# Two-layer attention block: later loads of the fifth and sixth group, and contractions filled up with zero rows

**Profiler page.** How to read it: one execution, slowest core, us unless ns; L and a number is a source line. 1 busy time by engine, 2 the same in 40 slices (tenths; PEclk the granted TensorE clock), 3 DMA queues, 4 the chain that set the end, 5 groups by cost and what they waited for, 6 DMA issues and landing times.

```text
span 763.4 us, 10780 instructions
## 1 busy us (share of the span) xinstructions
PE 649.0 (85%) x3933; PEld 288.3 (38%) x3933; DVE 423.1 (55%) x1079; ACT 339.3 (44%) x641; POOL 154.6 (20%) x201
## 2 busy tenths in 40 slices
PE   4589897776918989977889998999999999979994
PEld 2234343233302232332333333344453445436663
DVE  3687976756403466457788686875547510322313
ACT  4234462343313333434667575655545554433330
POOL 3723031424210112331402020311001001011000
PEclk9879897888565575757999698999999998589998
DMA  5763020010020000200201101010000000000000
GB/s 157 178 224 105 10 76 1 22 42 1 21 83 2 0 1 2 83 1 1 85 9 35 32 14 43 2 28 17 1 2 15 1 3 0 15 1 0 1 15 14
DMA packets 27846, 25.63 MB, mean 34 GB/s; under 512 B 7378, under 2 KB 24402, under 8 KB 27539
## 3 DMA queue, kind: packets, MB, share of 16 engines
q1 hardware_dynamic: 27410, 24.17, 10.9%
q0 software_dynamic: 384, 0.79, 0.4%
HBM read 17.30 MB, written 7.34 MB: 32 GB/s over the span
## 4 chain that ended last, share of the span: by engine, by line
PE 65%; DVE 18%; ACT 5%; issue 4%; SPq 3%; POOL 3%; DMA 2%; DVEq 0%; POOLq 0%; ACTq 0%
PE ps L910 14%; PE ps L893 11%; PE ps L986 9%; PE ps L1042 8%; DVE mparts L1275 8%; PE ps L870 8%; PE ps L975 3%; ACT pr L1062 3%; PE ps L969 3%; SPq L616 2%; PE ps L950 2%; PE ps L921 2%; PE ps L865 1%; PE ps L984 1%; DVE rstd L1213 1%
## 5 line engine op out<-in xcount | busy, mean ns | idle before, releaser
L1062 ACT ACTIVATE pr<-ps 128x512 f32<-128x512 f32 (+1 forms) x480 | 253.9, 555 | 313.1 <-PE ps L893 311.3
L1275 DVE TENSOR_REDUCE mparts<-ps 128x1 f32<-128x512 f32 (+1 forms) x480 | 284.0, 631 | 183.4 <-PE ps L870 182.1
L893 PE MATMUL ps<-qs,ks 51*128 51x512 bf16 (+7 forms) x576 | 175.9, 369 | 38.0 <-DMA qs<-nparts 22.3
L870 PE MATMUL ps<-ks,qs 48*128 48x512 bf16 (+7 forms) x576 | 172.9, 369 | 7.8 <-DVE mparts L1275 7.5
L910 PE MATMUL ps<-pr,vs 128*32 128x512 f32 (+3 forms) x1152 | 147.1, 588 | 0.0
L768 POOL TENSOR_SCALAR_AFFINE_SELECT pr<-pr 128x512 f32<-128x512 f32 x96 | 60.8, 634 | 375.9 <-ACT pr L1062 375.7
L893 PEld LDWEIGHTS ps<-qs,ks 51*128 51x128 bf16 (+1 forms) x576 | 47.4, 100 | 204.1 <-ACT pr L1062 106.0
L986 PE MATMUL ps<-w,work 128*128 128x128 f32 x512 | 76.9, 295 | 0.0
L1042 PE MATMUL ps<-feat,w 128*128 128x512 f32 x128 | 68.6, 646 | 2.7 <-DVE att L1177 2.1
L870 PEld LDWEIGHTS ps<-ks,qs 48*128 48x128 bf16 (+1 forms) x576 | 55.5, 106 | 34.5 <-DVE mparts L1275 17.8
L1124 ACT ACTIVATE work<-ps,b 128x512 f32<-128x512 f32 x64 | 43.8, 687 | 50.1 <-PE ps L1042 49.5
(11 more groups left out here) (131 smaller groups left out, 524.1 us busy)
## 6 DMA issues: line engine op xcount, KB each, us to landing
qs<-scr0q SPq DMA_DIRECT2D x48, 64.0 KB, 2.3
qs<-scr1q SPq DMA_DIRECT2D x84, 32.0 KB
ks<-scr1k SPq DMA_DIRECT2D x84, 32.0 KB
ks<-scr0k SPq DMA_DIRECT2D x36, 64.0 KB, 2.3
scr0q<-parts SPq DMA_DIRECT2D x4, 384.0 KB, 2.7
scr0k<-parts SPq DMA_DIRECT2D x4, 384.0 KB, 3.3
scr1q<-parts SPq DMA_DIRECT2D x4, 384.0 KB, 2.5
scr1k<-parts SPq DMA_DIRECT2D x4, 384.0 KB, 2.6
```

What stands on the lines that cost most here:

```text
L870: last = pe.matmul(bank[:, h, :], queries(F, 0, h0 + h, i * P, P), keys(F, 0, h0 + h, 512 * c, w), start=not diagonal, stop=True, skip_gro ...
L893: last = pe.matmul(to[:, h, :], keys(F, 3, h0 + h, j * P, P), queries(F, 3, h0 + h, qb * 512 + lo, n), start=True, stop=True)
L1062: act.activation(pr[:, st % PSLOTS, h0:h0 + nh, 0:STEPS[st][3]], scores_at(F, v), ACT.Exp, scale=GROUPS[F][0].scale).then_inc(exped, 1)
L1275: dve.tensor_reduce(mparts[:, F % SLOTS, h0:h0 + nh, i, c], maxes_at(F, u), AX_X, ALU.max).then_inc(taken, 1)
```

**Old kernel.**

- median of 3 runs: 764.11 us (761.58 to 764.96)
- the profiled execution: 765.25 us, span 763.4 us
- TensorE matmul: 649.0 us busy (85%)
- VectorE: 423.1 us (55%)
- ScalarE: 339.3 us (44%)
- GpSimd: 154.6 us (20%)
- granted TensorE clock, mean: 0.837
- idle before L893 until rows landed: 22.3 us in four waits
- GpSimd idle ahead of its first loads: 11.51 us, from 4.9 to 16.4 us
- GpSimd memset, 128x2048 f32: 1.80 us
- GpSimd memset of three rows of ones, 3x4096 bf16: 3.51 us

**Reference program.**

```python
# layer 0: 8 heads of 16, causal, with a rank-one term per head
scores = einsum('bhqd,bhkd->bhqk', q, k) * 0.25 + head_scales * q_proj * k_proj
x = layernorm(x + (softmax(causal(scores)) @ v) @ w_out)
# layer 1: 16 heads of 8, keys and values from a latent of 64, rope on q and k
h = rmsnorm(x, norm1); latent = layernorm(h @ Wdkv.T) * ln_g + ln_b
q, k, v = rope(h @ Wq.T), rope(latent @ Wuk.T), latent @ Wuv.T
x = x + (softmax(causal(q @ k.T / sqrt(8))) @ v) @ Wo.T
# one of 4 experts for each token
h = rmsnorm(x, norm2); e = argmax(h @ gate.T + gate_b)
x = layernorm(x + relu(h @ W1[e].T + b1[e]) @ W2[e].T + b2[e])
```

**Change tried.** The schedule gives the loads of group 4 (second half) and group 5, in counting from one the fifth and the sixth, positions 2.92 and 3.02 instead of 2.82 for both; the first half of group 4 goes from 2.15 to 2.16. The rows of group 3 lie between 2.82 and 2.92. Beside that, the maxima rows move to the last three of the 128 partitions (or of the 64 of a half), the ones in the keys' buffer are written over 32 partitions, the queries' buffer gets zeros there, and each contraction takes all rows up to there: the first pass 125 or 61 rows, the second 128 or 64. The latent and its two weights are filled from 64 to 128 rows. Memsets write two bfloat16 values as one float32. The memsets for slots 0 and 1 stand ahead of everything.

```diff
+TWO_ONES = struct.unpack("<f", b"\x80\x3f\x80\x3f")[0]
+MAXIMA = 3
-    out += [(-1.005 + 0.7 * F, ("pads", F)) for F in range(SLOTS)]
+    out += [(-1.99, ("pads", 0)), (-1.98, ("pads", 1)), (-0.62, ("pads", 2))]
     first = loads(0, ATT[0].groups)
     for i in range(2):
-        out += spread(between(0, i), *BETWEEN[0][i]) + [(BETWEEN[0][i][1], step) for _, step in first[2 * i:2 * i + 2]]
+        out += spread(between(0, i), *BETWEEN[0][i]) + [(NEXT[i], step) for _, step in first[2 * i:2 * i + 2]]
         out += spread(between(1, i), *BETWEEN[1][i])
-    out += loads(BETWEEN[0][1][1], ATT[0].groups + 1)
+    out += loads(NEXT[2], ATT[0].groups + 1)
...
+NEXT = (2.16, 2.92, 3.02)
...
-        wuk = sb("wuk", [LAT, 2, C])
-        wuv = sb("wuv", [LAT, C])
+        wuk = sb("wuk", [P, 2, C])
+        wuv = sb("wuv", [P, C])
-        latT = work[0:LAT, 3072:4096]
+        latT = work[:, 3072:4096]
...
# queries(); keys() alike
-                return qs[0:at.kprod + more, F % SLOTS, first:first + n]
+                return qs[0:P - MAXIMA + more, F % SLOTS, first:first + n]
             base, first = HALF * (h // 2), h % 2 * T + lo
-            return qs[base:base + at.kprod + more, F % SLOTS, first:first + n]
+            return qs[base:base + HALF - MAXIMA + more, F % SLOTS, first:first + n]
...
# rows()
-                            row = HALF * pair_of + at.kprod + p
+                            row = HALF * (pair_of + 1) - MAXIMA + p
-                    to, src = qs[at.kprod + p:at.kprod + p + 1, F % SLOTS, cols], nparts[0:n, place, p, :]
+                    to, src = qs[P - MAXIMA + p:P - MAXIMA + p + 1, F % SLOTS, cols], nparts[0:n, place, p, :]
...
# gpsimd
+            for t in (latT[LAT:P, :], wuk[LAT:P, :, :], wuv[LAT:P, :]):
+                pool.memset(t, 0.0).then_inc(made, 1)
+            pool.wait_ge(made, 10)
...
+            def halves_of(slot, part, n):
+
+                return (ks[part, slot, :, :].rearrange("p h t -> p (h t)")[:, 0:n].bitcast(F32),
+                        qs[part, slot, 0:n].bitcast(F32))
             def pads(slot):
                 pool.wait_ge(*before)
-                first = ATT[0].kprod
-                pool.memset(ks[first:first + 3, slot, :, :], 1.0).then_inc(done["pads"], 1)
+                keys32, queries32 = halves_of(slot, slice(96, P), HG * T)
+                pool.memset(keys32, TWO_ONES).then_inc(done["pads"], 1)
+                pool.memset(queries32, 0.0).then_inc(done["pads"], 1)
...
# ones(F), for groups 4, 5 and 6
                 for first in (32, HALF + 32):
-                    pool.memset(ks[first:first + 32, F % SLOTS, 0:2, :], 1.0).then_inc(done["ones"], 1)
+                    keys32, queries32 = halves_of(F % SLOTS, slice(first, first + 32), 2 * T)
+                    pool.memset(keys32, TWO_ONES).then_inc(done["ones"], 1)
+                    pool.memset(queries32, 0.0).then_inc(done["ones"], 1)
```

More of the change, by code:

```diff
@@ L18 @@
+import struct
 from contextlib import ExitStack
@@ L538, in keys @@
             if at.n == 0:
-                return ks[0:at.kprod + more, F % SLOTS, h, lo:lo + n]
+                return ks[0:P - MAXIMA + more, F % SLOTS, h, lo:lo + n]
             base = HALF * (h // 2)
-            return ks[base:base + at.kprod + more, F % SLOTS, h % 2, lo:lo + n]
+            return ks[base:base + HALF - MAXIMA + more, F % SLOTS, h % 2, lo:lo + n]
         def loaded(F, i):
@@ L603, in load @@
             if ("ones", F) in NTH:
-                queue.wait_ge(done["ones"], 2 * nth("ones", F))
+                queue.wait_ge(done["ones"], 4 * nth("ones", F))
             elif F >= SLOTS:
@@ L640, in weights @@
                 for dst, src in [(w_out[:, :], "w_out"), (wq2[:, 0, :], "WqT"), (wdkv[:, :], "WdkvT"),
-                                 (wuk[:, 0, :], "WukT"), (wuv[:, :], "WuvT"), (wo[:, :], "WoT"),
+                                 (wuk[0:LAT, 0, :], "WukT"), (wuv[0:LAT, :], "WuvT"), (wo[:, :], "WoT"),
                                  (norm_w[:, 0:1], "norm1"), (norm_w[:, 1:2], "norm2"),
@@ L720, in _ @@
             pool.wait_ge(made, 7)
-            before = [made, 7]
+            for t in (latT[LAT:P, :], wuk[LAT:P, :, :], wuv[LAT:P, :]):
+                pool.memset(t, 0.0).then_inc(made, 1)
+            pool.wait_ge(made, 10)
+            before = [made, 10]
+            def halves_of(slot, part, n):
+                return (ks[part, slot, :, :].rearrange("p h t -> p (h t)")[:, 0:n].bitcast(F32),
+                        qs[part, slot, 0:n].bitcast(F32))
             def pads(slot):
                 pool.wait_ge(*before)
-                first = ATT[0].kprod
-                pool.memset(ks[first:first + 3, slot, :, :], 1.0).then_inc(done["pads"], 1)
-                pool.wait_ge(done["pads"], nth("pads", slot))
+                keys32, queries32 = halves_of(slot, slice(96, P), HG * T)
+                pool.memset(keys32, TWO_ONES).then_inc(done["pads"], 1)
+                pool.memset(queries32, 0.0).then_inc(done["pads"], 1)
+                pool.wait_ge(done["pads"], 2 * nth("pads", slot))
             def halves():
@@ L749, in ones @@
                 for first in (32, HALF + 32):
-                    pool.memset(ks[first:first + 32, F % SLOTS, 0:2, :], 1.0).then_inc(done["ones"], 1)
-                pool.wait_ge(done["ones"], 2 * nth("ones", F))
+                    keys32, queries32 = halves_of(F % SLOTS, slice(first, first + 32), 2 * T)
+                    pool.memset(keys32, TWO_ONES).then_inc(done["ones"], 1)
+                    pool.memset(queries32, 0.0).then_inc(done["ones"], 1)
+                pool.wait_ge(done["ones"], 4 * nth("ones", F))
             def copy_v(F):
@@ L827, in _ @@
                     continue
-                before[:] = [done[kind], (2 if kind == "ones" else 1) * nth(*step)]
+                before[:] = [done[kind], {"ones": 4, "pads": 2}.get(kind, 1) * nth(*step)]
         @block.tensor
@@ L843, in maxima @@
                 if F == 0 and u == 0:
-                    pe.wait_ge(made, 7)
+                    pe.wait_ge(made, 10)
                 if u == NX0 and F in HALVED:
@@ L849, in maxima @@
                 if u == 0:
+                    if ("pads", F) in NTH:
+                        pe.wait_ge(done["pads"], 2 * nth("pads", F))
                     pe.wait_ge(qk_in[F % SLOTS][0], loaded(F, 0))
@@ L886, in scores @@
                         pe.wait_ge(rows_first, 48)
-                    if ("pads", F) in NTH:
-                        pe.wait_ge(done["pads"], nth("pads", F))
                 if F or v >= SCN:
@@ L1114, in _ @@
                     act.wait_ge(done["lat_turn"], nth("lat_turn", b, i))
-                    act.activation(latT[:, i * 512:(i + 1) * 512], side("lat_turn", b, i)[0:LAT, :], ACT.Identity,
+                    act.activation(latT[0:LAT, i * 512:(i + 1) * 512], side("lat_turn", b, i)[0:LAT, :], ACT.Identity,
                                    scale=ln_gb[:, 0:1], bias=ln_gb[:, 1:2]).then_inc(done["lat_feat"], 1)
@@ L1228, in partners @@
                 dve.wait_ge(w_in, 16 * 12)
+                dve.wait_ge(made, 10)
                 half = ATT[1].hd // 2
```

**Forecast.** TensorE was taken to bound the kernel, busy 85% of the span and nearly always at half clock in the middle. 764 - 17 (queue) - 30 (filling) = 717; predicted 720 us, 8 times in 10 between 690 and 749.

**After the run.** The kernel now needs 6.1% less time.

The changed kernel takes 716.0 us (714.14 to 717.83, 4 runs) against 762.85 us of the kernel before. The ratio is 0.9393, with a 95% interval from 0.9342 to 0.9445, so 46 us are gone. The profiled execution has a span of 712.3 us and a mean granted clock of 0.923, where it was 763.4 us and 0.837.

What follows compares the result with a forecast made beforehand.

Steps and rivals of the forecast that it cites:

- The wait goes: Fourth group's row transfers, queued behind the fifth and sixth groups' loads: with rows first, TensorE's 16.7 us wait goes.
- The queue's worth, 17 us: New queue order at the fourth group's rows: 17 us taken away, leaving 747 us.
- The filling raises the clock: Stretches from 180 to 360 us: more rows in use lift the clock from about 0.63 to 0.85; 30 us counted.
- the clock alone could ignore rows (747 us): Other case, middle of the kernel: the clock does not respond to rows in use, time 747 us; no separate chance given.
- Rows cost nothing in time: TensorE's contractions: duration goes by columns, so 125 or 128 rows cost no more than 48 or 99.
- The memsets hold nothing: GpSimd idles 11.5 us before first loads, absorbing extra memsets; slower case: they hold loads, idle time moves, 770 us, slower 0.03.
- Given back to the other engines: From 180 to 360 us: VectorE's maxima and dependent steps give back part of some 40 us, leaving 30 us.

**Why the time came out as predicted, though not every step of the prediction held.**

**The main cause.** Two parts of the change each make the kernel faster: the order of the queue and the height of the contractions. What they change is one wait of 16.7 us and, for the most part, TensorE's clock. The kernel before took 764.5 us beside these runs; with the loads moved behind the rows alone it took 731.7 us (ratio 0.9565), with the contractions filled alone 738.1 us (0.9628), with both 716.0 us (0.9393). With both, the mean granted clock rose from 0.837 to 0.923 and TensorE's busy time fell by 51.6 us (up to 6.8 of them may be missing records), with the work of the other engines unchanged. With the order alone 12.4 us of idle time went and 20.3 us of busy time. That the height matters is shown by the kernel with all of the change but the height, that is the new order and all memsets with the old number of rows in each contraction: it took 733.4 us.

**The wait goes: right.** I said that the fourth group's rows, queued behind the loads of the fifth and sixth group, held TensorE for 16.7 us, and that moving the loads removes this. It was 48 descriptors, where I had some 40, and they kept SyncE issuing from 210.5 to 227.8 us while the rows were ready at 211.9; they did not pause for the third group's last scores, issued at 213.6 us. The longest wait for rows is now 2.2 us, and the order alone took 17.1 us from the third group, from 83.6 to 66.5 us.

**The queue's worth, 17 us: the term that was mis-sized.** I priced the idle time alone. Measured, the order alone was worth 33 us, with an interval from 28 to 38 us. The missing 15 us lie in the fourth group, which took 72.8 us before and 57.8 us with the order alone. After the idle time the clock was 0.50 and stayed there through 34 us in which TensorE was busy 34.00 us (231 to 265 us). With the order alone, 30 us from the same part of the schedule ran at 1.00. The row was in the prediction, 29.85 busy microseconds at a clock of 0.57, but I gave it to the filling and not to the idle time ahead of it.

The Trainium skill, in "TensorE: Matmul & The Clock Gate", Part 1, has the same direction: the gate has two levels, full clock is released by activity and an idle stretch brings back half. The trace agrees on the levels, 0.50 and 1.00, and on the idle stretch. It also says that the engine's busy-ness sets the level; here that is not enough as the profile counts it, since 34.00 busy microseconds of 34 stayed at 0.50. Nor did each fall need an idle stretch: with the order alone the clock was 1.00 over 8 us with 7.79 us busy (384 to 392 us), and from 393 us on 0.50 over 13 us with 13.00 us busy.

**The filling raises the clock: right in kind, too large in size.** I counted 30 us for it beside the order. Beside the order it brought 13 to 17 us: from 0.9565 to 0.9393 of the time before is 13 us, between the medians of 731.7 and 716.0 us lie 16, and against the kernel with the memsets and nothing filled, 733.4 us, it is 17. Alone it brought 28 us. Two things made it less. The first is that I gave it the slow stretch of the fourth group, 13 to 15 us, which the order removes as well. With the filling alone, after an idle time of 18.4 us, the clock was 0.99 again from 229 us on, less than 5 us after work began at 224.8 us; with the order alone there was no such idle time. In the third to fifth group I had the clock go from 0.63 to 0.85; it went from 0.66 to 0.86, but to 0.77 by the order alone. The second is the time given back, which comes below. So the two errors cancelled: 17 + 30 was predicted, 33 + 13 measured, both 46 to 47. The right total is partly luck.

**That the clock alone could ignore rows (747 us): wrong.** I kept this as the other case, for the trace had a clock of 0.98 on 48 and 51 rows. The kernel with all memsets and the new order, but the short contractions, took 733.4 us and not 716, at a clock of 0.881. As for 0.98 on 48 and 51 rows: short contractions can run long at full clock (30 us at 1.00 with the order alone), but they lost it more often or were slower to regain it. The traces are at half clock for 169 us with the order alone and for 100 us with the filling beside it, added up over windows of 1 us. Filled, the longest stretch at half clock beyond the first 120 us was some 13 us; with the short ones it was 34 us and more in the kernel before and in the one with the order and the memsets, and about 20 us with the order alone.

**Rows cost nothing in time: right.** I said that a matmul over 125 or 128 rows takes no longer than one over 48 or 99. The Trainium skill, in "TensorE: Matmul & The Clock Gate", in the table of "Why this matters for your kernels", says that a single matmul over 32 rows takes as long as one over 128. At or near full clock the traces agree, over 48 to 128 rows: a maxima matmul of 512 columns took 380 ns on 96 rows and 381 ns on 125, 379 ns on 48 and 378 ns on 61; one of the second pass took 384 ns on 99 rows and 385 ns on 128.

**The memsets hold nothing: right.** I feared that they delay the first loads. The first loads were issued at 16.18 us against 16.38 us before; the last early memset ended near 13.7 us.

**Given back to the other engines: right in kind, too small in size.** From the clock I had some 40 us for the filling and let the other engines give back 10. Beside the order TensorE's busy time fell by 31.3 us (628.7 to 597.4, of which up to 6.8 may be missing records), but the span by 18.4, so 6 to 13 us came back as idle time. The traces without missing records show the same share: against the kernel with nothing filled, filling layer 0 alone took 14.3 us of busy time and 7.2 us of span, layer 1 alone 13.3 and 5.6. TensorE's waits for VectorE's maxima were 19.2 us before, 21.4 with the order alone and 25.0 us after (8.9, 8.4 and 7.7), those for rows 4.3 with the order alone and 9.2 after, those for exponentials 12.9, 13.0 and 14.5 us.

What stays open: the part of each pass and of each layer. Filling layer 0 alone gave 723.9 us, layer 1 alone 725.6 us, and all but the first pass 726.7 us, each between 733.4 and 716.0 us, but their intervals overlap. That the slow stretch of the fourth group was owed to the idle time ahead of it is read from one trace of each kernel. How soon short contractions regain the clock is not settled: on the same work it took 34 us in the kernel with the memsets and nothing filled, and 12 us with the order alone. The fill of the latent was not tried alone. That it is the count of rows in use, and not something else that goes with it, is the reading of these runs; why the chip's clock should follow it was not tested.

**What to carry to other kernels.**

Price an idle stretch of TensorE with what follows it: look at the granted clock behind the gap, and if the pipe is full at 0.50 there, a part of that time may belong to the gap as well. Where a stream of matmuls stays at half clock with a full pipe and its contractions use only part of the partitions, filling them with zero rows is nearly free and worth a trial; expect a part of the busy time that it saves, here about a half, to come back as waits for the other engines. Two remedies for the same slow stretch do not add up; each must be run alone to know what it is worth.

**What the runs showed of the hardware that was not expected.**

- A full pipe does not bring the clock back by itself: 34.00 of 34 us busy at 0.50 in the kernel before, and 33.50 of 34 us at 0.51 with the maxima on 48 rows.
- The clock fell without an idle stretch: with the order alone TensorE was busy 7.79 of 8 us at 1.00 (384 to 392 us) and then 13.00 of 13 us at 0.50 (393 to 406 us).
- Rows that add only zeros changed the clock. With the same memsets and the same order, 125 and 128 rows in place of 96 and 99 (61 and 64 in place of 48 and 51, and 128 in place of 64 for the latent) moved the mean clock of the profiled runs from 0.881 to 0.923 and the time from 733.4 to 716.0 us.
- The time of a kernel scatters with its clock: the kernel with the filling alone had a run of 732.8 us at a clock of 0.914 and one of 743.4 us at 0.892.
- GpSimd's memset goes by elements and not by bytes or partitions: three partitions of 4096 bfloat16 took 3.51 us, and 32 partitions of 2048 float32, the same bytes in each partition, 1.80 us, as did 32 partitions of 2048 bfloat16 in the kernel before.
